# Convolution stage: which engine copies the transposed matches out of PSUM

**Trace summary.** One profiled execution on the slowest core, in us unless ns is written; L12 is line 12 of the kernel. 1 busy time (PEld: TensorE's weight loads), 2 busy tenths in 40 slices (PEclk: granted clock), 3 DMA queues, 4 the chain that ended last, 5 costly groups with the idle time before them and its releaser, 6 DMA issues.

```text
span 378.3 us, 7396 instructions; the slowest of 8 cores (370.4 to 378.3 us)
## 1 busy us (share of the span) xinstructions
PE 339.5 (90%) x2643; PEld 191.4 (51%) x2643; DVE 277.3 (73%) x639; ACT 271.7 (72%) x790; POOL 236.6 (63%) x273
## 2 busy tenths in 40 slices
PE   5599989999999997689999998899999999997855
PEld 5474456666666664479643243444454435443324
DVE  1778277786877855285789977879798888988671
ACT  1243388687876875313675669999999999999991
POOL 0269054545536455100999913689998999899983
PEclk9955599999999999999999999999999999999988
DMA  6330001022020110110300000000000000000000
GB/s 130 125 62 25 0 2 30 2 57 42 17 58 2 31 30 2 28 29 2 83 1 2 0 0 1 2 1 15 3 14 0 16 1 16 0 15 1 16 2 28
DMA packets 5683, 8.39 MB, mean 22 GB/s; under 512 B 897, under 2 KB 3332, under 8 KB 5646
## 3 DMA queue, kind: packets, MB, share of 16 engines
q1 hardware_dynamic: 5646, 7.92, 8.9%
HBM read 2.41 MB, written 1.05 MB: 9 GB/s over the span
## 4 chain that ended last, share of the span: by engine, by line
PE 53%; ACT 28%; DVE 12%; issue 3%; DMA 2%; POOL 1%; SPq 1%; DVEq 0%
ACT junk L1201 12%; ACT z_ring L1213 8%; PE ps L386 7%; PE ps L388 6%; PE ps L387 6%; PE ps L674 5%; PE ps L572 4%; DVE z_ring L1024 3%; PE ps L556 3%; PE ps L542 3%; PE ps L520 3%; PE ps L742 2%; DMA x_pix<-in_x 2%; PE ps L393 2%; PE ps L670 2%
## 5 line engine op out<-in xcount | busy, mean ns | idle before, releaser
L1322 POOL TENSOR_TENSOR acc<-z_ring,acc 128x512 f32<-128x512 f32 x69 | 88.5, 1283 | 14.4 <-ACT z_ring L1213 7.1
L1024 DVE SCALAR_TENSOR_TENSOR z_ring<-ps,ssq,rows_bc 128x256 f32<-128x256 f32 x208 | 86.3, 478 | 1.8
L1201 ACT ACTIVATE junk<-ps 128x256 f16<-128x256 f32 x208 | 81.1, 467 | 0.8 <-PE ps L732 0.5
L1213 ACT ACTIVATE z_ring<-z_ring 128x1024 f32<-128x1024 f32 x52 | 60.0, 1159 | 1.1 <-DVE z_ring L1024 1.1
L1201 ACT ACTIVATION_READ_ACCUMULATOR junk<-ps 128x1 f32 x208 | 58.1, 292 | 0.0
L1265 POOL TENSOR_TENSOR big<-big,rz 128x512 f32<-128x512 f32 (+1 forms) x28 | 26.2, 935 | 43.2 <-DVE rz L880 43.2
L729 PE MATMUL ps<-big,ot 128*128 128x512 f16 x104 | 39.5, 380 | 7.4 <-DVE z_ring L1024 7.4
L1305 POOL TENSOR_TENSOR z_ring<-w_taps,feat 128x512 f32<-128x512 f32 x20 | 27.2, 1385 | 25.0 <-ACT feat L1135 25.0
L730 PE MATMUL ps<-big,ot 128*128 128x512 f16 x104 | 39.4, 379 | 0.0
L874 DVE TENSOR_TENSOR big<-ps,big 128x256 f16<-128x256 f32 (+1 forms) x28 | 10.9, 390 | 29.2 <-ACT big L1101 29.2
L1094 ACT ACTIVATE big<-ps 64x512 f32<-64x512 f32 x49 | 28.6, 584 | 2.3 <-PE ps L542 2.0
(11 more groups left out here) (208 smaller groups left out, 846.8 us busy)
## 6 DMA issues: line engine op xcount, KB each, us to landing
z_ring<-z_ring SPq DMA_DIRECT2D x7, 256.0 KB, 3.5
x_pix<-in_x SPq DMA_DIRECT2D x4, 256.0 KB, 4.6
res_even<-z_ring SPq DMA_DIRECT2D x4, 256.0 KB, 4.0
out<-out_sb SPq DMA_DIRECT2D x8, 128.0 KB, 2.1
feat<-in_w_qkv SPq DMA_DIRECT2D x1, 768.0 KB, 7.8
res_odd<-z_ring SPq DMA_DIRECT2D x3, 256.0 KB, 4.0
res_odd<-feat SPq DMA_DIRECT2D x2, 256.0 KB, 3.5
feat<-in_w_out SPq DMA_DIRECT2D x1, 256.0 KB, 5.4
```

The source lines that it names most:

```text
L1024: last = V.scalar_tensor_tensor(z_ring[:, slot, u, at], ps[:, pair_bank(2 * p + u), at], ssq[:, slot, 2, n:n + 1], rows_bc[:, 0, :], ALU.m ...
L1201: last = A(junk[:, g % 4 * 2 + o, :], ps[:, pair_bank(g), o * C:(o + 1) * C], ACT.Square, accum_out=ssq[:, g // 2 % ZR, 0, n:n + 1])
L1213: A(z, z, ACT.Prelu, alpha=NEG_SLOPE).then_inc(S["l_ready"], 1)
L1322: G.tensor_tensor(acc[:, u, :], *terms, ALU.add).then_inc(S["l_added"], 1)
```

**Old kernel.**

- time, median of 2 runs: 379.83 us (379.19 to 380.46)
- the profiled execution: 380.12 us
- its span, slowest core: 378.3 us (cores 370.4 to 378.3)
- busy on that core: PE 90%, DVE 73%, ACT 72%, POOL 63%
- groups of the convolution: about 225 us to the end; the third tile's copy is near 245, the last one's at 335
- granted TensorE clock, 190 to 360 us: 1.00

**Task.**

```python
def _L1_conv_ref(local_feat, global_feat, pos, W, conv_w, conv_b, ln_gamma, ln_beta):
    b, t, nd, c = local_feat.shape            # 8, 32, 32, 256
    n = t * nd
    feat = local_feat.reshape(b, n, c)
    norm = feat / jnp.maximum(jnp.linalg.norm(feat, axis=-1, keepdims=True), 1e-12)
    A = jnp.einsum('bnc,cc,bcm->bnm', norm, W, jnp.swapaxes(norm, 1, 2))
    A = A.reshape(b, n, t, nd)
    top_A = jnp.argmax(A, axis=-1)            # per pixel and image row: the first best match
    top_feat = local_feat[jnp.arange(b)[:, None, None], jnp.arange(t)[None, None, :], top_A]
    x = jnp.swapaxes(top_feat.reshape(b * n, t, c), 1, 2)
    y = lax.conv_general_dilated(x, conv_w, window_strides=(1,), padding='VALID',
                                 dimension_numbers=('NCH', 'OIH', 'NCH'), feature_group_count=c)
    y = jnp.swapaxes(y + conv_b[None, :, None], 1, 2)
    mu = jnp.mean(y, axis=-1, keepdims=True)
    var = jnp.mean(jnp.square(y - mu), axis=-1, keepdims=True)
    ln = (y - mu) * lax.rsqrt(var + LN_EPS) * ln_gamma + ln_beta
    act = jnp.where(ln >= 0, ln, NEG_SLOPE * ln)
    return jnp.mean(act, axis=1).reshape(b, t, nd, c)

x = x + _L0_conv_ref(_gn(x), ...)
x = x + _L1_conv_ref(_gn(x), ...)
```

**Modification.** For tiles 2 to 7 the copy of the transposed marks from PSUM to `eq_t` (128 x 1024, 16 bits) is VectorE's. It has the same place in the list, `turn`, which on VectorE stands behind the normalisation of group s+3, as it stood on ScalarE behind the squares, ramp and square root of that item. VectorE also waits for its own copy, which the selection in `count` reads. Tiles 0 and 1 are as before.

```diff
@@ block.vector: near(tile, stage)
                     V.tensor_tensor(eq[:, at], sim, a_max[:, n].unsqueeze(2).broadcast_to([P, ROWS // 2, COLS]), ALU.is_equal).then_inc(S["a_eq"], 1)
+                elif stage == "turn" and tile >= 2:
+                    dve.wait_ge(S["et_ready"], tile + 1)
+                    V.tensor_copy(eq_t[:].rearrange("p t n -> p (t n)"), ps[:, NEAR_BANK, :].bitcast(F16)).then_inc(S["et_copied"], 1)
+                    dve.wait_ge(S["et_copied"], tile + 1)
                 elif stage == "count":
@@ block.scalar: near(tile, stage)
-                if stage == "turn":
+                if stage == "turn" and tile < 2:
                     act.wait_ge(S["et_ready"], tile + 1)
                     A(eq_t[:].rearrange("p t n -> p (t n)"), ps[:, NEAR_BANK, :].bitcast(F16), ACT.Copy).then_inc(S["et_copied"], 1)
```

**Forecast.** It took ScalarE to bound the kernel from the third tile on. A net +1.7 us a tile over six tiles gave +10 us, lowered to +9 us: 388.5 us, 8 times in 10 between 381.5 and 393 us.

**Outcome.** New time over old: 1.0165, so slower.

The changed kernel took 384.91 us (median of 11 runs, 380.84 to 385.83) against 379.87 us before (10 runs). The medians differ by 1.3%; the ratio of the executions compared is 1.0165, with a 95% interval of 1.0117 to 1.0212. It is slower by 5 to 6 us, and the interval leaves open whether that is more than 2%.

The account below looks back on a forecast made before the run.

Parts of the forecast that it names:

- The main cause: In TensorE's in-order list: counting matmuls waiting for VectorE's later copy hold the next group's pairs; counts start 1.8 us later.
- What sets the pace: From the third tile on: ScalarE sets the pace, its squares waiting only 0.5 us for TensorE; VectorE stood idle 22.5 us.
- What the saving on ScalarE is worth: On ScalarE: a copy of 1.02 us taken off six times, about 6 us of the busiest engine.
- How long the copy takes: On VectorE: a whole copy takes 1.2 us, or about 0.7 us if 16-bit data go at twice the pace.
- The net for one tile: Squares of the pairs behind the counts: +1.7 us a tile, or +1.2 us (+7 us in all) with the fast copy.
- Catching up: On ScalarE over six tiles: no idle time in which to catch up, so the delays add to +10 us.
- The other side: TensorE's lead of two groups covers the later counts, ScalarE never waits, 6 us come off: 374 us; no separate chance given.
- The sum: Whole kernel: +10 us over six tiles, taken as +9 us for tiles where TensorE was held anyway; 388.5 us predicted.

**Why the prediction was right in its direction and too high in its size.**

The prediction was 388.5 us, slower, between 381.5 and 393; measured were 384.91 us, against 379.87 before. It gave 0.58 to slower by over 2% and 0.39 to a change within 2%; the measured ratio, 1.0165, lies within 2%, though its interval reaches 1.0212, so the less likely of the two came as far as the runs tell.

- **The main cause.** The loss comes from TensorE's wait for the later copy. The prediction said that TensorE, which works through its list in order, would hold its counting matmuls and the pairs behind them until VectorE had finished the group's four normalisations and then the copy. That is what happened, and it was shown from four sides. In the changed kernel the counts waited 8.6 us for the copy in six tiles, and ScalarE's wait for the pairs rose from 0.5 to 10.4 us. With VectorE's copy put ahead of the four normalisations the time fell by 8 us, to 376.76 us. With the counts moved behind the next pairs on TensorE alone, VectorE unchanged, it fell to 376.51 us, while the same move in the kernel before gave 379.84 against 379.73. And in the kernel before, with ScalarE's copy kept, a wait of the counts for a dummy of the copy's length in the copy's place took 385.27 us: the whole loss, from the wait.
- **What sets the pace.** It took ScalarE as the engine that sets the pace in the convolution, and VectorE as one with time to spare. Right for VectorE: with a dummy of 0.68 us a tile added to it alone, and nothing waiting for it, the kernel took 380.33 us against 379.85, and VectorE's idle time in front of its reciprocals fell by 3.7 us of the 4.1 us added. VectorE's load is not the cause. It was not right that ScalarE had no idle time (see the point on catching up).
- **What the saving on ScalarE is worth.** It counted 6 us, six copies of 1.02 us. ScalarE's instructions overlap a little: with the copy one square root followed the other after 3.47 us, without anything between them after 2.56 us, so the six copies cost 5.5 us. With VectorE's copy ahead of the normalisations, the kernel took 376.76 us against 379.73, and with the counts behind the next pairs 376.51: the stretch from the first to the last square root shrank by 2.6 and 3.7 us. Why not by the whole 5.5? The prediction had TensorE stop only for PSUM banks. But its transposes also wait for VectorE's marks (0.66 us below), and the pairs that ScalarE needs next stand behind them. In the kernel before:

```profile
280.59 0.62 PE L704 MATMUL ps<-ident_h,eq 128*128 128x128 f16 x8 [0.66 <-DVE eq L988]
...
285.11 0.33 ACT L1216 ACTIVATE ssq<-ssq,cols 128x4 f32<-128x4 f32 x1
```

  While those pairs were made, ScalarE was busy with its copy (281.82 to 282.84). Without the copy it waits for them. In the changed kernel:

```profile
284.65 0.38 ACT L1205 ACTIVATE junk<-ps 128x256 f16<-128x256 f32 x1 [0.47 <-PE ps L732]
```

  The next root came 3.30 us behind the last (283.89 to 287.19) and not 3.47 (281.64 to 285.11). Of about 0.9 us saved in this tile, 0.17 were left when the counts were reached.
- **How long the copy takes: a step that missed.** It gave two durations, 1.2 us (from 686 ns for 512 elements of 32 bits; doubling that would be 1.37, and it does not say why less) and 0.7 us if 16-bit data go twice as fast, and built its time on the first. The six copies took 0.68 us each. That is 0.5 us a tile, 3 us in all, and most of the distance between 388.5 and 384.91 us. The Trainium skill, "VectorE: DVE Perf Modes", section "Why PSUM operands drop a tier", says that any operand in PSUM caps VectorE at the mode 2×_1P, which packs two 16-bit values into a read, and at the plain pace for fp32. By that rule 1024 elements of 16 bits can take as little time as 512 of 32 bits; the trace agrees, 681 ns beside 686.
- **The net for one tile.** With the fast copy it had +1.2 us a tile and +7 us in all. In the fifth tile, near 285 us, the squares of the pairs behind the counts began 1.25 us later than before, counted from the start of the square root ahead of the copy (4.90 us against 3.65). That figure was right, and for its reason: it is set by the path from the normalisations over the copy and the counts to the pairs, on which ScalarE's free time has no part.
- **Catching up: the other step that missed.** It held that ScalarE has no idle time in which to catch up, because it waited only 0.5 us for TensorE. The spacing of its square roots shows more. In the kernel before, near the next tile's similarities, two roots are 3.03 us apart and not 2.56:

```profile
292.90 0.30 ACT L1216 ACTIVATE ssq<-ssq,cols 128x4 f32<-128x4 f32 x1
...
295.93 0.29 ACT L1216 ACTIVATE ssq<-ssq,cols 128x4 f32<-128x4 f32 x1
```

  The list of waits has 0.18 us for this interval. In the changed kernel none of the intervals outside the copies and the counts, from the third tile on, is over 2.65 us. Over the whole stretch the six intervals with the copy became 1.7 us shorter, the six with the pairs behind the counts 9.7 us longer, and all the others together 2.2 us shorter; that is the +5.8 us from the first to the last square root, or 1.0 us a tile. So the 2.2 us are what was made good. The waits listed for ScalarE, 9.9 us more than before, do not give this sum: behind a listed wait of 1.31 us the roots are 4.14 us apart, 1.58 more than 2.56, as the second pair of the group also came late.
- **The other side.** It named as the strongest rival that TensorE's lead of two groups would cover the late counts, with 374 us. The lead does not: it ends at the counts, since the pairs that would keep it stand behind them. Once the counts stand behind those pairs, the kernel takes 376.51 us.
- **The sum.** 379.83 and its +9 us make 388.8; it wrote 388.5, which changes nothing.

**What to carry to other kernels.**

Before an instruction is moved to an engine with idle time, ask when its result comes out there, not only whether the time is free: in that engine's order it stands behind work that itself waits for the engine being relieved. Here the kernel took 384.91 us with the copy behind the four normalisations and 376.76 us with the same copy on the same engine ahead of them. Then look at the consumer: an engine that works in order may have the wait for the result ahead of work that the bottleneck needs. Here moving that wait one item later was worth as much (376.51 us).

And read an engine's lost time from the spacing of an instruction that comes once per item, not only from the list of waits: 0.5 us of listed waits hid about 2 us here, which a later delay could use up.

**What the runs showed of the hardware that was not expected.**

The recorded durations of ScalarE's short instructions grow while it has no pause, though their starts stay 0.36 us apart. In the changed kernel the squares right behind a wait are shown with 0.38 us, and with 0.43 us some 5 us after the last pause:

```profile
288.79 0.38 ACT L1205 ACTIVATE junk<-ps 128x256 f16<-128x256 f32 x1 [1.31 <-PE ps L732]
...
294.79 0.43 ACT L1205 ACTIVATE junk<-ps 128x256 f16<-128x256 f32 x1
...
295.15 0.43 ACT L1205 ACTIVATE junk<-ps 128x256 f16<-128x256 f32 x1
```

Their mean is 468 ns in the kernel before and 415 ns in the changed one, which waits more. So a fall in that mean is no gain: the spacing of the starts is what counts.
